# A decoder block with cross-attention and experts: head reordered at chunk borders, experts scatter-add weighted rows

## The diff under test

In the head, the order on each engine is written anew. `norms` and `make_cats` of chunk a go to f = 0, `mask` and `states` to f = 4; `project` and `take_projected` go from f = 1 of a chunk to the border before it (and before `turn_n2` for chunk 1); `moments`, `factors` and `apply` of chunk c go to the border behind it, ahead of `turned_hi`; the transposed x1 goes through banks 0 and 1; four pieces, not two, come before the loop, and the last border has four. Before the loop `roots1(1)` goes ahead of `residual(0)`, and `roots2(0)` ahead of `w2_lo`.

In `route`, x2 is stored twice: as rows of 258 floats, with the two gates in the last two, and as the first content of `totals`, 2048 rows plus spare ones. In `experts` the gather brings the gates along; VectorE picks the one that belongs to the slot (`which`), and y is weighted before it leaves. The scatter adds to `totals` in DRAM, and waits until the scatter of the previous tile has landed. `combine` becomes `last_norm`: four loads of totals, issued by SP still in `experts`, layer norm factors in two groups of ten and six tiles, output by ScalarE and, for the last three tiles, VectorE, and four stores.

```diff
-    BORDER = [(2, 6), (6, 10), (10, 12), (12, 14)]
-    PIECE_BANKS = [4, 5] + [i % 2 for i in range(len(pieces) - 2)]
+    EARLY = 4
+    BORDER = [(4, 6), (6, 8), (8, 10), (10, 14)]
+    PIECE_BANKS = [4, 5, 6, 7] + [i % 2 for i in range(len(pieces) - EARLY)]
...
@@ SP
-            store_x1(3)
             first["spread_rs"](sp, 0, 2)
+            store_x1(3)
...
@@ ScalarE, in the loop over c and f
-                    if f == 1 and c >= 1 and a < NC:
-                        take_projected(a)
                     if f == 3 and c >= 1:
                         take_x1(c - 1)
                     if f == 4 and a < NC:
                         take_cats(a)
                     gelu(c * FT + f)
-                    if f == 2 and c >= 1:
-                        apply(c - 1)
...
                 if a < NC:
                     squares2(a)
                 if a + 1 < NC:
                     squares1(a + 1)
                 if a < NC:
                     scale_h2(a)
-                for i in range(*BORDER[c]):
-                    piece_hi(i)
-                if a < NC:
+                    for i in range(*BORDER[c]):
+                        piece_hi(i)
+                    apply(c)
                     turned_hi(a)
+                    if a + 1 < NC:
+                        take_projected(a + 1)
...
@@ VectorE
             states(0)
+            roots1(1)
+            roots1_end(1)
             residual(0)
+            roots2(0)
             v.wait_ge(w_hi_ok, 2)
             v.tensor_tensor(w2_lo[:], w2_32[:], w2_hi[:].bitcast(F32), ALU.subtract).then_inc(w_lo_ok, 1)
-            roots2(0)
-            roots1(1)
-            roots1_end(1)
             turned_lo(0)
...
+                    if f == 0 and a < NC:
+                        norms(a)
                     gelu_lo(c * FT + f)
-                    if f == 0 and c >= 1:
-                        moments(c - 1)
-                    if f == 1 and c >= 1:
-                        factors(c - 1)
-                    if f == 2 and a < NC:
-                        norms(a)
-                    if f == 3 and a < NC:
+                    if f == 0 and a < NC:
                         make_cats(a)
-                    if f == 5 and a < NC:
+                    if f == 4 and a < NC:
                         mask(a)
-                    if f == 6 and a < NC:
                         states(a)
+                    if f == 6 and a < NC:
                         residual(a)
-                    if f == 7 and a < NC:
-                        roots2(a)
...
-                sums(c)
-                for i in range(*BORDER[c]):
-                    piece_lo(i)
                 if a < NC:
-                    turned_lo(a)
+                    roots2(a)
                     if a + 1 < NC:
                         roots1(a + 1)
                         roots1_end(a + 1)
+                sums(c)
+                moments(c)
+                if a < NC:
+                    for i in range(*BORDER[c]):
+                        piece_lo(i)
+                    factors(c)
+                    turned_lo(a)
+                    if c >= 1:
+                        first["rms"](v, k, 0, c - 1)
...
@@ TensorE
-                    if f == 1 and c >= 1 and a < NC:
-                        project(a)
...
                 for i in range(*BORDER[c]):
                     piece(i)
...
+                if c >= 1 and a < NC:
+                    pe.wait_ge(z_ok, DH * (c + 1))
+                    first["square_sums"](pe, 0, c - 1)
                 if a < NC:
                     turn_n2(a)
+                    if a + 1 < NC:
+                        project(a + 1)
```

```diff
@@ route
-            sp.dma_start(io["x2"].rearrange("(t p) d -> p t d", p=P), x2[:]).then_inc(kept, 16)
-            sp.wait_ge(kept, 16)
+            sp.dma_start(rows[:, :, 0:D], x2[:]).then_inc(kept, 16)
+            sp.dma_start(io["totals"][0:T].rearrange("(t p) d -> p t d", p=P), x2[:]).then_inc(kept, 16)
+            sp.wait_ge(gates_ok, TOP)
+            sp.dma_start(rows[:, :, D:], gate_rows[:]).then_inc(kept, 16)
+            sp.wait_ge(kept, 16 * 3)
...
-            k.step(v.tensor_tensor(row_of[:], found[:], empty[:], ALU.add))
+            k.step(v.tensor_scalar(which[:, :, 0], found[:], float(T), None, ALU.is_lt))
+            k.step(v.tensor_scalar(which[:, :, 1], found[:], float(T), None, ALU.is_ge))
+            k.step(v.scalar_tensor_tensor(out=folded[:], in0=which[:, :, 1], scalar=-float(T), in1=found[:], op0=ALU.mult, op1=ALU.add))
+            k.step(v.tensor_tensor(row_of[:], folded[:], empty[:], ALU.add))
...
@@ experts
-            sp.dma_start(shared["rows_back"], io["x2"].rearrange("(t p) d -> p t d", p=P)).then_inc(shared["ld_back"], 16)
+            sp.wait_ge(y_out[0], 16 * SH * (TILES // 2 + 1))
+            sp.wait_ge(y_out[1], 16 * SH * (TILES // 2))
+            totals = io["totals"][0:T].rearrange("(t p) d -> p t d", p=P)
+            for c in range(NC):
+                sp.dma_start(shared["rows_back"][:, c * TPC:(c + 1) * TPC], totals[:, c * TPC:(c + 1) * TPC]).then_inc(shared["loaded"][c], 16)
...
-            def give(i, slot):
+            def give(i, slot, earlier=None):
                 pool.wait_ge(y_ok, SH * i + 1)
+                if earlier is not None:
+                    pool.wait_ge(y_out[1 - slot], 16 * SH * earlier)
...
-                    pool.indirect_dma_start(out=io["results"], out_offset=bass.IndirectOffsetOnAxis(rows[:, slot * SH + s:slot * SH + s + 1], 0),
-                                            in_=y[slot][:, s], in_offset=None).then_inc(y_out[slot], 16)
+                    pool.indirect_dma_start(out=io["totals"], out_offset=bass.IndirectOffsetOnAxis(rows[:, slot * SH + s:slot * SH + s + 1], 0),
+                                            in_=y[slot][:, s], in_offset=None, compute_op=ALU.add).then_inc(y_out[slot], 16)
...
@@ VectorE, turn of the next tile
+                v.tensor_tensor(picked[:], xg[slot][:, :, D:], which[:, bass.ds(i * SH, SH)], ALU.mult).then_inc(picked_ok, 1)
+                v.wait_ge(picked_ok, i + 1)
+                v.tensor_reduce(weight[:, slot], picked[:], AX_X, ALU.add).then_inc(weight_ok, 1)
...
+                    v.wait_ge(weight_ok, i + 1)
+                    v.tensor_scalar(weighed[:, s], b2[:, bass.ds(ex * D, D)], weight[:, slot, s:s + 1], None, ALU.mult).then_inc(weighed_ok, 1)
+                    v.wait_ge(weighed_ok, i * SH + s + 1)
                     v.wait_ge(y_mm, i * SH + s + 1)
                     if s == 0 and not warm_up:
                         v.wait_ge(y_out[slot], 16 * SH * n)
-                    v.tensor_tensor(y[slot][:, s], bank[3 + s][:, 0:D], b2[:, bass.ds(ex * D, D)], ALU.add).then_inc(y_ok, 1)
+                    v.scalar_tensor_tensor(out=y[slot][:, s], in0=bank[3 + s][:, 0:D], scalar=weight[:, slot, s:s + 1],
+                                           in1=weighed[:, s], op0=ALU.mult, op1=ALU.add).then_inc(y_ok, 1)
```

More of the change, by code:

```diff
@@ L739, in _ @@
                     k.mark(v.tensor_copy(bias[:, 2 * DH:3 * DH], bi[:, 2 * DH:3 * DH]))
-                    k.step(v.tensor_copy(bias[:, 3 * DH:], bi[:, 5 * DH:]))
+                    k.mark(v.tensor_copy(bias[:, 3 * DH:], bi[:, 5 * DH:]))
+                    values_lo(3)
+                    v.wait_ge(down_mm, NC * FT)
+                    for h in range(DH):
+                        first["slots_lo"](v, 0, 0, h)
                     first["slots_lo"](v, 0, LAST, 0)
+                    for cc in range(1, LAST):
+                        for h in range(DH):
+                            first["slots_lo"](v, 0, cc, h)
+                    v.wait_ge(vchain, k.base + k.n)
             dest["steps"] = k.n
```

238 lines of the change are left out of this document (122 added, 116 removed).

## The program it belongs to

```python
# layer 1: x1 = layernorm(x + attn(x)); attn, with rms norms:
out = gate * causal_conv(h_norm, k_base_kernel)                       # 4 taps
q, k = l2norm(h_norm @ u), l2norm(h_norm @ v)                         # rank 16
A = einsum('bir,bjr,rij->bij', q * alpha, k, gamma ** (i - j) * tril)
h2 = h + (out + A @ h_norm) @ proj_w.T + proj_b
attn = h2 + gelu(rmsnorm(h2) @ mlp_w1 + b1) @ mlp_w2 + b2             # 256 -> 1024 -> 256

# layer 2: x2 = layernorm(x1 + xattn(x1, ctx)): the tokens are slots over 1601
# context rows; 3 rounds of softmax over the slots' scores, update and a GRU cell

# layer 3: out = layernorm(x2 + experts(x2)), 8 experts, the best 2 for each token
top_v, top_i = top_k(softmax(x2 @ router_w + router_b + expert_bias), 2)
top_v = top_v / (sum(top_v) + 1e-9)
for e in range(8):
    acc += gates[:, e] * (gelu(x2 @ W1[e] + B1[e]) @ W2[e] + B2[e])
```

## The kernel as it stood

| | |
|---|---|
| median of three runs | 1377.22 us (1376.03 to 1378.42) |
| the profiled execution | 1376.68 us |
| its span in the trace | 1374.5 us |
| mean granted clock of TensorE | 0.924 of full speed |
| busy in the span: PE, DVE, ACT, POOL | 1194.8, 886.2, 725.4, 239.2 us |
| moved by DMA | 63.46 MB, mean 46 GB/s |

### Its profile

The page is one execution under the profiler, slowest core; times in us unless marked ns, Lnnn a source line. Parts: engine busy times, 40 slices in busy tenths (PEclk is TensorE's granted clock), DMA queues, the critical chain, the costliest instruction groups (busy, mean ns, idle before and its releaser), DMA issues. The chain is left out here.

```text
span 1374.5 us, 19434 instructions
## 1 busy us (share of the span) xinstructions
PE 1194.8 (87%) x6246; PEld 997.2 (73%) x6246; DVE 886.2 (64%) x1988; ACT 725.4 (53%) x1279; POOL 239.2 (17%) x293
## 2 busy tenths in 40 slices
PE   4687969759999999999999999999646999999960
PEld 2465656747877778787788788788536999999960
DVE  4535343578776567877566877755665777777747
ACT  3424343637667333767433566733324777777744
POOL 1110101000000000000000000000014656666623
PEclk9788888979999999999999999999757999999985
DMA  7201000000000000000000000060560111111144
GB/s 262 70 0 46 1 24 0 24 24 1 1 0 1 32 16 8 1 0 1 32 8 11 6 0 1 1 245 31 183 215 24 47 46 42 42 42 42 46 135 133
DMA packets 45481, 63.46 MB, mean 46 GB/s; under 512 B 7201, under 2 KB 35555, under 8 KB 45283
## 3 DMA queue, kind: packets, MB, share of 16 engines
q1 hardware_dynamic: 40244, 50.52, 11.2%
q0 software_dynamic: 4416, 12.06, 2.9%
q10 hardware_dynamic: 754, 0.03, 0.0%
HBM read 50.21 MB, written 12.39 MB: 46 GB/s over the span
## 5 line engine op out<-in xcount | busy, mean ns | idle before, releaser
L77 PE MATMUL x_psum<-x_s_lo,x_kq_hi 128*128 128x512 f32 (+1 forms) x312 | 126.0, 404 | 8.0 <-PEq L241 4.3
L77 PE MATMUL x_psum<-x_p_lo,x_v_hi 128*128 128x512 f32 (+1 forms) x312 | 124.4, 399 | 0.0
L78 PE MATMUL x_psum<-x_s_hi,x_kq_lo 128*128 128x512 f32 (+1 forms) x312 | 123.4, 396 | 0.0
L79 PE MATMUL x_psum<-x_p_hi,x_v_hi 128*128 128x512 f32 (+1 forms) x312 | 123.3, 395 | 0.0
L78 PE MATMUL x_psum<-x_p_hi,x_v_lo 128*128 128x512 f32 (+1 forms) x312 | 123.3, 395 | 0.0
L79 PE MATMUL x_psum<-x_s_hi,x_kq_hi 128*128 128x512 f32 (+1 forms) x312 | 123.2, 395 | 0.0
L1186 DVE CUSTOM_DVE_ANT_0 x_e<-x_psum,x_rsb,x_rs 128x512 f32<-128x512 f32 (+1 forms) x117 | 86.4, 747 | 48.9 <-PE x_psum L79 47.9
L1036 POOL TENSOR_TENSOR x_sq<-x_sq 128x512 f32<-128x512 f32 x12 | 15.5, 1291 | 578.4 <-ACT x_sq L1022 578.4
L77 PE MATMUL e_bank<-e_w_lo,e_g_hi 128*128 128x256 f32 x368 | 107.7, 293 | 0.1
L77 PE MATMUL e_bank<-e_xT_lo,e_w_hi 128*128 128x256 f32 x368 | 105.0, 285 | 2.3 <-DVE e_xT_lo L1915 1.4
L78 PE MATMUL e_bank<-e_xT_hi,e_w_lo 128*128 128x256 f32 x368 | 104.7, 284 | 0.0
(11 more groups left out here) (353 smaller groups left out, 3284.1 us busy)
## 6 DMA issues: line engine op xcount, KB each, us to landing
w<-in_w SPq DMA_DIRECT2D x16, 1024.0 KB, 12.5
w<-scratch_results SPq DMA_DIRECT2D x8, 512.0 KB, 7.8
x_rsb<-scratch_thin_inv SPq DMA_DIRECT2D x12, 256.0 KB, 3.9
x_rsb<-scratch_thin_rs SPq DMA_DIRECT2D x9, 256.0 KB, 3.9
h_x<-in_x SPq DMA_DIRECT2D x4, 512.0 KB, 6.0
sT<-in_xT SPq DMA_DIRECT2D x4, 512.0 KB, 7.2
h_w<-in_mlp_w SPq DMA_DIRECT2D x2, 1024.0 KB, 10.3
scratch_x<-h_x SPq DMA_DIRECT2D x4, 512.0 KB, 3.3
```

Of the source, the lines that this page charges most:

```text
L77: pe.matmul(out, w_hi, x_lo, start=start, stop=False)
L78: pe.matmul(out, w_lo, x_hi, start=False, stop=False)
L79: return pe.matmul(out, w_hi, x_hi, start=False, stop=stop)
```

## On the chip

Change in run time: -4.8%.

The changed kernel takes 1309.97 us (median of 4 runs, 1308.93 to 1311.61) against 1376.62 us for the kernel before beside it: ratio 0.9518, 95% interval 0.95 to 0.9536. That is 66.7 us less; forecast were 50. The direction was right; the time lies 2 us under the lower end of the range.

What follows compares the result with a forecast made beforehand. Bounds: TensorE's gaps and half clock in the head, TensorE in the experts, VectorE to watch in the tail. Terms -34.8 + 6.7 - 3.2 - 3.9 + 0.65 + 2 - 17.5 = -50 gave 1327 us, range 1312 to 1350.

Steps and rivals of the forecast that it cites:

- chunk interiors: Head, inside chunks: qcat wait goes (-11.9), x1 wait goes (-10.9), six half-clock stretches behind them (-12): -34.8 us.
- three borders: Head, between chunks: VectorE's and ScalarE's longer chain delays the next up; +3.2, 0 and +3.5, in all +6.7 us.
- before the loop: Before the head's loop: rs2 ready earlier, first up at 55 to 56 instead of 59.2; -3.2 us (bounds 0 and -6).
- end of head: From last down to first score: the new chain takes 16.9 instead of 21.1 us; -3.9, though four pieces lie there.
- attention and routing: Routing: three added VectorE steps of 0.2 each before the barrier, +0.65 us; the added stores taken as hidden.
- expert loop: Experts: TensorE's, VectorE's additions of about 1.1 us per tile barely hide; +2 us (bounds 0 and 7).
- tail: After the experts: fewer loads, no weighing or summing, earlier loads by SP; -17.5 us (bounds -19.5 and -13).
- The head gives back: Rival, head's borders: each costs 4 us more and start and end give nothing; 1346 us, chance 22%.
- VectorE paces the experts: Rival, expert loop: each tile loses 0.6 us with a GpSimd cast in the way; 1339 us, chance 13%.
- the adding scatter holds GpSimd: Rival, experts: above 2.4 us per scatter every further microsecond costs 46 us; 1424 at 4.5 us; chance 5%.
- All goes well: Rival: clock holds at borders, state waits go, experts cost nothing, start gives its 6 us; 1313 us, chance 12%.
- The signs: Right if chunk waits go, first score near 263, up 17 to 19 us after last down, expert loop without gaps.

Runs made afterwards that it cites:

- e3: Changed kernel with turned_hi and take_projected ahead of apply on ScalarE at each border, and turned_lo ahead of factors on VectorE: 1302.60 us.
- e1: Only the changed head, with routing, experts and combine of the kernel before: 1328.98 us.
- e2: The head of the kernel before, with the changed routing, experts and last norm: 1357.23 us.
- e10: Changed kernel with the six border pieces in the PSUM banks of up, so project needn't wait for them: 1313.37 us.
- e11: Changed kernel with moments and factors behind turned_lo, out of the border's chain, and apply behind the gelu of f=1: 1301.91 us.
- e14: e12 with VectorE's work behind the border sorted by due time, and apply behind the gelu of f=2: 1293.95 us.
- e12: e11 with the border pieces in the PSUM banks of up, as in e10: 1300.28 us.
- e15: Kernel before with make_cats moved to f=2, behind norms, and nothing else (states stay late): 1362.00 us.
- e16: Kernel before with mask and states moved to f=4 and nothing else (cats stay late): 1374.73 us.
- e8: Kernel before with make_cats moved to f=2 and mask and states moved to f=4, nothing else: 1354.01 us.
- e7: Changed kernel with the scatters overwriting rows of totals instead of adding to them: 1306.67 us.

## Afterwards

### Why the prediction was off, step by step

| step | predicted | measured |
|---|---|---|
| chunk interiors | -34.8 | -41.1 |
| three borders | +6.7 | -2.0 |
| before the loop | -3.2 | -4.9 |
| end of head | -3.9 | -2.9 |
| attention and routing | +0.65 | +2.5 |
| expert loop | +2 | +0.5 |
| tail | -17.5 | -19.6 |
| span | -50 | -67.5 |

(Measured: differences of the two traces between the same events; `project` and its wait taken from the chunks and counted at the borders, and so is the slow `up` behind the third, as in the prediction.)

*Borders: the step that failed.* Half of the 17.5 us that the span was off lies here. The mechanism was right, e3 shows it, but its sum was 8.7 us too high. At the first border I had 18.7 and a slow `up` of 1.3; measured are 15.8 and none. "or +18.7 if the clock has dropped in the wait" and "the next `up` starts slow (+1.3)" are 2.7 of the 4.2: the clock did drop, but over tiles of `project` that ran inside TensorE's wait for `turned_hi`, and it was back by the `up`. These 2.7 us are no firm saving: in e1's execution of the same head the last two tiles were slow and the border took 17.8, near what was forecast. The rest is the chain: roots2 ended at +0.5, not +1.6 (0.9 at the end of the chain), and two tiles cost 0.9 each, not 1.2 (0.6). The second was forecast by the same sum and measured 16.0, with no slow `up`. At the third the slow `up` came (1.3) and the chain was 0.7 shorter.

*Interiors: a term was missing.* The qcat and x1 gaps went as forecast, and the six slow stretches behind them came to some 2.1 us each, where 2 were taken. What had no term is the fall of the clock in `outputs`: TensorE's busy time in chunk 1 fell by 7.7 without `project`, 3.0 of it in `outputs` and the next `up`. I counted half clock only right behind a gap of the earlier trace rows and didn't look at how long `outputs` and the next `up` took; these three stretches were worth 11 us, their wait for h_S included. So the gain was 11.9 + 10.9 + 12.5 + 11 = 46.3; the waits for `g_lo` (7.2 us, before 1.6) took back 5.6, and the first three `up`s of chunk 0, slow now (5.8 us, before 4.5), 1.3. Of the measured 41.1 that leaves 1.7 us in small differences that I can't put down to one cause. Why the clock falls in `outputs` in some orders and not in others stays open.

*Tail, routing, experts.* The last norm began when the totals landed, 1.4 us sooner after the last matmul than summed, and the chain behind it was 0.8 shorter. Routing: the three VectorE steps cost 0.7 between the last lane product and the gather's index copy, as forecast; another 0.6 came earlier, and 1.1 between first score and routing, whose cause is open (it is 0.4 in e1 and nothing in e2, so neither half brings it alone). The expert loop hides VectorE's additions: TensorE's only wait there is 1.4 us, at its start, as before. The new `tensor_scalar` averages 0.56 us, against 0.345 for the shortest, and still fits.

*The rivals.* "The head gives back" was wrong for the reason just given. What it feared comes in small when slow tiles lie right before the `up`, as in the traces of e10 and e1. "VectorE paces the experts" and "the adding scatter holds GpSimd" did not come: 1.91 us stay under the 2.4 from which it would have counted. "All goes well" (1313) was the nearest, 3 us off; 12% was too little for it. It came near in part by luck: it had the state waits gone and the start's full 6 us (4.9 came), and the clock holding at the borders, which it didn't; it had not the clock in `outputs`, which made up for that.

*The signs.* The waits went and the expert loop stayed without a gap, as named for a right forecast. The first score came at 247.9, not near 263, and the first two borders took 15.8 and 16.0 us, not 17 to 19: both pointed at the head.

### What to carry to other kernels

Where an engine has a fast and a slow level, price a pause by everything that ran slowly in the same loop body, not by the stretch right behind it, and remove two pauses together before judging either: together they may be worth more than alone (2 to 7 us here). A wait before work that would have waited anyway is free, slow clock included; moving that work earlier won nothing and perhaps cost some (e10). Profile the same order more than once before a difference of 2 us is explained. After shortening a chain, look for whom the next queue lets wait: e11 won 15 us at the borders and kept 8, and sorting VectorE's work by who waits for it (e14, on top of e12) brought another 6.

### What the hardware showed unexpectedly

- An indirect scatter that adds in DRAM costs GpSimd 1.91 us against 1.16 without the addition in the same kernel, and twice the packets in its queue (8832 against 4416).
- Cutting a long GpSimd instruction into short ones hardly shortens what VectorE loses when VectorE's own instructions are small: three steps of 0.17 us took 0.66, 0.58 and 0.58, in all 1.45 us lost against 1.8. `scalar_tensor_tensor` is held up like the others (0.57 instead of 0.16).
- TensorE's clock fell in `outputs` or right behind it in 9 chunks of 9 in the traces of the kernel before and with one pause removed (e15, e16), and in 0 of 3 with both moves (e8). Which chunk falls in the changed kernel's variants stays open.
- The same head, line for line, took 193.6, 195.2 and 195.7 us in three traces (the changed kernel, e7, e1).
